# Moving exponent bits and tile-norm chains to GpSimd, and 128 more columns per block to VectorE, in a fused attention and expert kernel

## The chip, the cores and the metric

The kernel runs on one core of a Trainium2 chip. The metric is the device time of one execution in microseconds, the median of three runs. Five engines work from their own instruction queues: TensorE (PE in the profile), VectorE (DVE), ScalarE (ACT), GpSimd (POOL), and SyncE (SP), which here only issues transfers. They meet at semaphores: an instruction waits until a counter has reached a value.

## The reference

For each of 4 batches of 1024 tokens and 16 heads of 8 dimensions the scores are formed once. Then, for each of 16 "wavelengths", they are scaled by a squared cosine, go through a softmax over the keys and weigh the values; the 16 results are averaged with weights. (The cosine of the tiny Kerr term is taken as 1 where a check at run time finds the scores small enough.) After the output projection and a residual come a layer norm, a routed layer of 8 experts (top 2 of 9, exact Gelu), a residual and a second layer norm:

```python
def wl_step(acc, wl):
    m = cpm[None, :, None, None]
    scores = jnp.einsum('bhqd,bhkd->bhqk', Q * m, K * m) * SCALE
    scores = scores * jnp.cos(KERR * scores * scores)
    attn = jax.nn.softmax(scores, axis=-1)
    return (acc + jnp.einsum('bhqk,bhkd->bhqd', attn, V) * iw, None)
x = _layernorm(x + attention(x)); x = _layernorm(x + experts(x))
```

## The kernel before

**The main stream.** There are 64 heads, counted `n` through all batches, and 16 wavelengths for each; one wavelength of one head is called a wave here (w0 to w15). The scores of a head are 128 partitions x 8192 columns (8 key tiles of 1024). ScalarE makes `exp(scale * scores)` of a wave into one of two `ring` slots (L694). For the eight odd waves of a head ("short" waves, `WAVES`) it leaves out the last 1536 columns (`EARLY_COLS`, `LATE_COLS`, L84). VectorE makes those by bit arithmetic, one block for each odd wave (blocks 0 to 7 for w1, w3 ... w15).

**A block** has three stages. The biased bits: score times a scale plus an offset, as an integer, in `vprobs` (L952 on VectorE for blocks 0, 1, 4 and 7; L643 on GpSimd for the blocks of `POOL_BLOCKS`, 2, 3, 5 and 6). Then `exponents` masks out mantissa and power (L955, L956). Then `polynomials` runs three two-operand passes (L961, L962, L964). `vexp_step` counts VectorE's steps, `pool_bits` those of GpSimd. `blocks_of` (L966) sets the order: at wave index `at` of a head VectorE does one stage of block `(at + 3) // 2`, so at w13 to w15 it makes block 0 and the exponents of block 1 of the next head.

**TensorE** takes a wave when ScalarE has filled it: `weigh_values` (L772) multiplies ring columns with the values `vh` (L797), and for a short wave VectorE's columns with `vlast`, the scaled values of the last two key tiles (L804, L812), then frees the slot (`slot_free`). ScalarE may start wave w+2 when TensorE has freed wave w. Before w0 of a head TensorE also waits for `vh_ready` (L787): the head's values must have been loaded and scaled. Between waves TensorE does the score matmuls of the next head (L746, L754, L765), the transposes of the sums (L822), and the work of a 128-token tile.

**Heads in pairs.** The first 16 heads ("early") have no tile work. After that each pair of heads, an even one (`part=1`) and an odd one (`part=2`), carries one tile of the previous batch: in the even head the projection, the first norm, the transposed norm (`tile_transpose`, L837, which TensorE does after w11), the router and the hidden layer (`tile_slice`, after w12 to w15); after w3 of the odd head the Gelu on ScalarE (L726); in the odd head the second matmuls (`tile_part_two`), `add_experts` and the second norm (`tile_finish`, L1040). There are 24 such pairs. A norm (`layer_norm`, L480) is bn_stats, bn_aggr, a chain of 11 dependent operations on one column (L490 to L496: add epsilon, a seed, three Newton steps) and a scaling (L498), all on VectorE.

**GpSimd** (`pool_main`, L655): for head n it copies the head's scales (L635), makes the bits of four blocks, then waits for the buffer of the head before last, loads the values of head n+1 (`put_values`, L617, a transfer of its own queue) and scales them (L623), which counts `vh_ready`. That comes after block 6, that is around w9 of head n. It also stores finished tiles (`store_tile`).

**SyncE** (`sync_main`, L575) loads the queries and keys of the heads and the tile's inputs and weights, in one written order.

Of the kernel before, what the change touches and what calls it, by code (L numbers as in the profile page):

```python
# [27 lines left out]
P = 128  # L28
# [49 lines left out]
POOL_BLOCKS = (2, 3, 5, 6)  # L78
# [5 lines left out]
EARLY_COLS, LATE_COLS = 1536, 1536  # L84
VCOLS = max(EARLY_COLS, LATE_COLS)
VTILES = 2
assert VCOLS <= VTILES * S - HALF
# [9 lines left out]
def build(nc, x, wq, bq, wk, bk, wv, bv, wo, bo, pm, iw, rw, rb, w1, w2, out):  # L97
# [9 lines left out]
    with ctx:  # L107
# [55 lines left out]
        pool_scale = tile_small[:, 78:78 + 2 * POOL_WAVES].rearrange("p (a w) -> p a w", a=2)  # L163
# [19 lines left out]

        scale_step, probe_step, pool_probe = sem("scale_step"), sem("probe_step"), sem("pool_probe")
# [57 lines left out]
        def pool_setup(pool):  # L242
            for started in (peak_made, probs_ready, tr_full,
                            tr_read, att_made, att_stored, gen_scores, gen_tr, ff_x1, ff_gelu, ff_expert,
                            ff_added, ff_stored, tile_x1_made, tile_parts, tile_added, tile_out_free, tile_logits_made):
                pool.sem_inc(started, START)
# [48 lines left out]
        def tensor_setup(pe):  # L295
# [62 lines left out]
            for k in range(KT):  # L358
                shifted_tile(pe, 0, k)

        def vector_setup(dve):
# [90 lines left out]
            for k in range(KT):  # L452
                copy_scores(dve, 0, k)
# [26 lines left out]
        def layer_norm(then, src, dst, nt, views, dve):  # L480
# [18 lines left out]
            return last  # L499

# [45 lines left out]
        def store_att(sp, b):  # L546
# [25 lines left out]
        tile_step, tile_done, tile_stored, tile_out_free = (  # L572
            sem("tile_step"), sem("tile_done"), sem("tile_stored"), sem("tile_out_free"))

        def sync_main(sp):  # L575
            with sp.Fori(1, H + 1) as m:
                sp.wait_ge(sc_full, USES * m)
                load_head(sp, m)
            sp.wait_ge(sc_full, USES * (H + 1))
# [7 lines left out]
            def tile_loads(i, ahead):  # L587
# [5 lines left out]
                load_weights(sp, w1_cols, 1)  # L593
                if ahead:
                    m = 2 * (i + FIRST_PAIR) + 2
                    sp.wait_ge(sc_full, USES * m)
                    load_head(sp, m)
# [3 lines left out]
                if ahead:  # L601
                    sp.wait_ge(sc_full, USES * (m + 1))
                    load_head(sp, m + 1)
                for k in range(2):
                    sp.wait_ge(tile_parts, 4 * i + k + 1 + START)
                    load_weights(sp, w2_cols, k + 2)

            for b in range(1, B):
# [6 lines left out]
                tile_loads(b * KT - 1, b < B - 1)  # L615

        def put_values(pool, n, buf):  # L617
            pool.dma_start(vh[:, buf, :, VAT:VAT + D],
                           v_dram[bass.ds(n // H, 1), :, bass.ds(n % H, 1)].rearrange("o p i t d -> p (o i t) d")).then_inc(v_loaded, 16)
# [6 lines left out]
        def copy_values(pool, n, buf):  # L626

            pool.wait_ge(slot_free, W * (n - 1) + SLOTS)
            put_values(pool, n, buf)

        def head_bits(pool, n, buf, stored=None, cols=LATE_COLS):
# [6 lines left out]
            for block in POOL_BLOCKS:  # L638
                pool.wait_ge(sc_free, USES * (n + 1))
                pool.wait_ge(slot_free, SLOTS + W * n + WAVES[block - VBUFS] + 1)  # L640
                pool.wait_ge(vexp_step, share(n, block))
                apart(pool)
                nc.gpsimd.tensor_scalar(vprobs[:, block % VBUFS, 0:cols].bitcast(I32),  # L643
                                        scores[:, buf, KT - VTILES:KT, :].rearrange("p k s -> p (k s)")[:, S * VTILES - cols:S * VTILES],
                                        pool_scale[:, buf, WAVES[block] - POOL_FIRST:WAVES[block] - POOL_FIRST + 1], BITS_AT_ZERO, ALU.mult, ALU.add).then_inc(pool_bits, 1)
                if stored is not None and block == POOL_BLOCKS[1]:
                    store_tile(pool, stored)

        def store_tile(pool, i):
            pool.wait_ge(tile_done, i + 1)  # L650
            pool.dma_start(out_tiles[bass.ds(i, 1)].rearrange("o p e -> p (o e)"), tile_out[:, :]).then_inc(tile_stored, 16)
            pool.wait_ge(tile_stored, 16 * (i + 1))
            pool.sem_inc(tile_out_free, 1)

        def pool_main(pool):  # L655
            pool.sem_inc(slot_free, SLOTS)
            all_stored(pool)
            put_values(pool, 0, 0)
            head_bits(pool, 0, 0, cols=EARLY_COLS)
            put_values(pool, 1, 1)  # L660
            head_bits(pool, 1, 1, cols=EARLY_COLS)
            copy_values(pool, 2, 0)
            with pool.Fori(1, FIRST_PAIR) as i:
                head_bits(pool, 2 * i, 0, cols=EARLY_COLS)
                copy_values(pool, 2 * i + 1, 1)
                head_bits(pool, 2 * i + 1, 1, cols=EARLY_COLS)
                copy_values(pool, 2 * i + 2, 0)

            def pair_bits(i, stored=None, last=False):
                n = 2 * (i + FIRST_PAIR)  # L670
                head_bits(pool, n, 0, stored)
                copy_values(pool, n + 1, 1)
                head_bits(pool, n + 1, 1)
                if not last:
                    copy_values(pool, n + 2, 0)
            last_tile = PAIRS - FIRST_PAIR - 1
            pair_bits(0)
            with pool.Fori(1, last_tile) as i:
                pair_bits(i, i - 1)
            pair_bits(last_tile, last_tile - 1, True)  # L680
            store_tile(pool, last_tile)
# [75 lines left out]

# [869 lines left out]
```

## Time and profile before

| | |
|---|---|
| median of 3 runs | 6828.77 us (6828.11 to 6829.66) |
| the profiled execution | 6827.7 us, span 6826.1 us |
| ScalarE busy | 6652.5 us, 97% |
| VectorE busy | 6088.1 us, 89% |
| TensorE busy | 6052.6 us, 89%, mean granted clock 0.957 |
| GpSimd busy | 643.2 us, 9% |

Busy is the time in which an engine ran an instruction; idle time of an engine that is not the bound costs nothing. In the timeline a row is: start (us from the span's start), duration, engine, line, operation, tiles, count, and in brackets the idle time just before with what ended it. In the groups a row is: line, engine, operation, tiles, shapes, count, busy us, mean ns of one, idle us before it with releasers.

### The profile page before, as it was taken

The numbers are of one execution on the slowest core, as the hardware profiler recorded it, in microseconds if no ns is written. First come the engines' busy times: TensorE is split into PE (matmuls) and PEld (weight loads), VectorE is DVE, ScalarE is ACT, GpSimd is POOL, SyncE is SP. The second block draws the span as 40 slices with busy tenths as digits, with TensorE's granted clock in tenths as the row PEclk, the third lists the DMA queues.
The fourth block names the chain that finished last, engine by engine and source line by source line (L and its number), as shares of the span: only waits on it lengthen the run. The fifth ranks groups of instructions, "written<-read, shape, count | busy, mean of one in ns | idle before, by whom it ended". The sixth has DMA issues, their size and how long they took to land.

```text
span 6826.1 us, 123341 instructions
## 1 busy us (share of the span) xinstructions
PE 6052.6 (89%) x48068; PEld 2279.4 (33%) x48068; DVE 6088.1 (89%) x6716; ACT 6652.5 (97%) x1209; POOL 643.2 (9%) x568
## 2 busy tenths in 40 slices
PE   7888888888889899889898998989899898989988
PEld 3222222222333333333333333333333333333335
DVE  8888888888999999999999999999999999999983
ACT  6999999999999999999999999999999999999993
POOL 1011101101101100000001011000001000010000
PEclk8999999999999999999999999999999999999999
DMA  2000000000101001000010010010010100100101
GB/s 62 3 4 5 5 3 5 5 3 5 34 22 31 19 29 30 17 29 28 23 31 24 22 31 19 29 31 19 28 31 20 30 27 20 31 22 26 30 17 35
DMA packets 60503, 150.88 MB, mean 22 GB/s; under 512 B 11168, under 2 KB 27424, under 8 KB 59680
## 3 DMA queue, kind: packets, MB, share of 16 engines
q1 hardware_dynamic: 52960, 136.89, 6.4%
q0 software_dynamic: 2816, 3.68, 0.7%
q8 instruction: 436, 7.14, 0.4%
q10 hardware_dynamic: 4160, 2.10, 0.1%
q14 instruction: 131, 1.07, 0.1%
HBM read 132.14 MB, written 10.49 MB: 21 GB/s over the span
## 4 chain that ended last, share of the span: by engine, by line
ACT 48%; PE 30%; issue 14%; ACTq 5%; DVE 3%; POOL 0%; DVEq 0%; POOLq 0%
ACT ring L694 46%; PE pv L797 20%; ACTq L691 4%; PE sc L854 2%; PE pv L812 2%; PE tr L822 2%; PE sc L746 1%; PE sc L1406 1%; PE tr L1416 1%; ACT tile_h L726 1%; PE sc L765 1%; DVE ring L962 1%; ACTq L692 1%; ACT L726 0%; DVE rowmax L924 0%
## 5 line engine op out<-in xcount | busy, mean ns | idle before, releaser
L694 ACT ACTIVATE ring<-scores 128x6656 f32<-128x6656 f32 (+1 forms) x1023 | 6438.2, 6384 | 16.8 <-PE pv L797 10.4
L797 PE MATMUL pv<-ring,vh 128*32 128x512 f32 x29696 | 3956.9, 629 | 693.0 <-ACT ring L694 688.8
L797 PEld LDWEIGHTS pv<-ring,vh 128*32 128x32 f32 x29696 | 989.6, 114 | 3296.2 <-issue 2123.3
L804 PE MATMUL pv<-vpower,vlast 128*32 128x512 f32 x3072 | 974.0, 597 | 0.0
L643 POOL TENSOR_SCALAR vprobs<-scores,tile_small 128x1536 int32<-128x1536 f32 x256 | 395.7, 1546 | 5747.0 <-DVE vprobs L964 3245.3
L964 DVE SCALAR_TENSOR_TENSOR vprobs<-ring,vprobs 128x1536 f32<-128x1536 f32 x512 | 900.1, 1758 | 17.6
L961 DVE SCALAR_TENSOR_TENSOR vprobs<-ring,vprobs 128x1536 f32<-128x1536 f32 x512 | 897.3, 1753 | 19.7 <-issue 10.3
L962 DVE SCALAR_TENSOR_TENSOR ring<-ring 128x1536 f32<-128x1536 f32 x512 | 896.3, 1751 | 0.0
L924 DVE TENSOR_REDUCE rowmax<-sc 128x1 f32<-128x1024 f32 x512 | 601.4, 1216 | 67.9 <-PE sc L746 65.6
L934 DVE COPY scores<-sc 128x1024 f32<-128x1024 f32 (+1 forms) x512 | 601.3, 1215 | 14.3 <-PE sc L765 13.9
L955 DVE TENSOR_SCALAR ring<-vprobs 128x1536 int32<-128x1536 int32 x512 | 511.6, 999 | 20.8 <-POOL vprobs L643 9.9
L812 PE MATMUL pv<-vprobs,vlast 128*32 128x512 f32 x3072 | 529.3, 592 | 0.0
L956 DVE TENSOR_SCALAR vpower<-vprobs 128x1536 int32<-128x1536 int32 x512 | 486.4, 950 | 0.0
L822 PEld LDWEIGHTS tr<-fold,numer 128*128 128x128 f32 x3072 | 371.6, 191 | 323.1 <-issue 321.4
L822 PE MATMUL tr<-fold,numer 128*128 128x64 f32 x3072 | 424.3, 281 | 0.8 <-DVE numer L977 0.8
L977 DVE COPY numer<-pv 128x512 f32<-128x512 f32 x384 | 263.3, 686 | 173.8 <-PE pv L812 134.1
L746 PE MATMUL sc<-kt_,qt 8*128 8x512 f32 x2048 | 336.5, 643 | 25.0 <-DVE rowmax L924 24.9
L765 PE MATMUL sc<-qt,kt_ 9*128 9x512 f32 x2048 | 304.5, 645 | 1.8 <-DVE scores L934 1.3
L952 DVE TENSOR_SCALAR vprobs<-scores,scales_log 128x1536 int32<-128x1536 f32 (+1 forms) x256 | 259.0, 1012 | 7.8 <-DVE tile_z L1004 6.9
L984 DVE RECIPROCAL recip<-tr 128x48 f32<-128x48 f32 (+1 forms) x192 | 80.7, 420 | 198.0 <-PE tr L822 198.0
L804 PEld LDWEIGHTS pv<-vpower,vlast 128*32 128x32 f32 x3072 | 241.7, 111 | 0.0
L812 PEld LDWEIGHTS pv<-vprobs,vlast 128*32 128x32 f32 x3072 | 125.5, 110 | 314.6 <-issue 314.6
(179 smaller groups left out, 2821.6 us busy)
## 6 DMA issues: line engine op xcount, KB each, us to landing
tile_w<-in_L_ffn_w SPq DMA_DIRECT2D x192, 512.0 KB, 3.8
qt<-q_scratch SPq DMA_DIRECT2D x256, 36.0 KB
kt_<-k_scratch SPq DMA_DIRECT2D x256, 36.0 KB
ring<-in_L_ffn_w SPq DMA_DIRECT2D x2, 2048.0 KB, 10.5
ring<-in_L_attn_x ACTq DMA_DIRECT2D x4, 512.0 KB, 7.6
q_scratch<-ring SPq DMA_DIRECT2D x4, 512.0 KB, 5.2
k_scratch<-ring SPq DMA_DIRECT2D x4, 512.0 KB, 5.6
v_scratch<-ring SPq DMA_DIRECT2D x4, 512.0 KB, 5.4
```

Source lines behind the costliest of these rows:

```text
L694: nc.scalar.activation(ring[:, i % SLOTS, 0:cols], scores[:, bass.ds(n % 2, 1), :, :].rearrange("p o k s -> p (o k s)")[:, 0:cols], ACT.Ex ...
L797: last = nc.tensor.matmul(sums(g, begin, min(end, edge)), vh[:, buf, kt, window], ring[:, w % SLOTS, begin:min(end, edge)], start=(first a ...
L804: nc.tensor.matmul(sums(g, begin, end), vlast[:, buf, kt - KT + VTILES, 0, window], vpower[:, at, begin - edge:end - edge], start=False, s ...
L812: last = nc.tensor.matmul(sums(2 * qh + kt % 2, begin, end), vlast[:, buf, kt - KT + VTILES, 1, window], vprobs[:, at, begin - edge:end - ...
L822: last = nc.tensor.matmul(tr[:, 0, at * 2 * VC:(at + 1) * 2 * VC], numer[:, blk * P:(blk + 1) * P], fold[:, :], start=True, stop=True)
L924: nc.vector.tensor_reduce(rowmax[:, t:t + 1], sc[:, t % 2, :], axis=AX.X, op=ALU.max).then_inc(sc_free, 1)
L934: nc.vector.tensor_copy(scores[:, bass.ds(m % 2, 1), k, :].rearrange("p o s -> p (o s)"), sc[:, use % 2, :]).then_inc(sc_free, 1)
L955: nc.vector.tensor_scalar(mant.bitcast(I32), bits, MANTISSA, ONE, ALU.bitwise_and, ALU.bitwise_or).then_inc(vexp_step, 1)
L956: nc.vector.tensor_scalar(vpower[:, at, 0:cols].bitcast(I32), bits, EXPONENT, None, ALU.bitwise_and).then_inc(vexp_step, 1)
L961: nc.vector.scalar_tensor_tensor(probs, mant, EXP2_GAMMA, probs, ALU.add, ALU.mult).then_inc(vexp_step, 1)
L962: nc.vector.scalar_tensor_tensor(mant, mant, EXP2_ALPHA, mant, ALU.add, ALU.mult).then_inc(vexp_step, 1)
L964: nc.vector.scalar_tensor_tensor(probs, mant, EXP2_BETA, probs, ALU.add, ALU.mult).then_inc(vexp_step, 1)
```

## The change

- `POOL_BLOCKS` is now (0, 1, 2, 3, 5, 6): GpSimd makes the bits of blocks 0 and 1 too. VectorE keeps those of 4 and 7. The bits of blocks 0 and 1 of head n+1 are made at the end of head n (`pool_head`).
- All short waves leave 1664 columns to VectorE instead of 1536.
- Of the two tile norms VectorE keeps the statistics (`tile_stats`) and the scaling (`tile_scaled`); the 11 steps between are GpSimd's (`pool_norm`). VectorE works through `polynomials` between the two.
- The values are loaded by SyncE, a head earlier than they are used (`values_behind`); GpSimd scales them (`scale_values`) as the first thing of `pool_head(n)`. The finished tile is stored by SyncE.
- In the first head the score tiles use more PSUM banks (`first_place`). The last tile's second norm and the tail's residual sums stand before the last copy of the sums.

```diff
-POOL_BLOCKS = (2, 3, 5, 6)
+POOL_BLOCKS = (0, 1, 2, 3, 5, 6)
-EARLY_COLS, LATE_COLS = 1536, 1536
+EARLY_COLS, LATE_COLS = 1664, 1664
...
+        def tile_stats(then, src, dve):
+            then(nc.vector.bn_stats(t_norm[0][:, 0, :], src))
+            apart(dve)
+            nc.vector.bn_aggr(t_norm[1][:, 0, :], t_norm[0][:, 0, :]).then_inc(norm_stats, 1)
+        def tile_scaled(src, dst, i, which, dve):
+            dve.wait_ge(pool_norm_step, POOL_NORM_STEPS * (2 * i + which + 1))
+            return nc.vector.tensor_scalar(dst, src, t_norm[1][:, 0, 0:1], t_norm[3][:, 0:1], ALU.subtract, ALU.mult)
...
+        def values_behind(sp, n):
+            sp.wait_ge(slot_free, W * (n - 1) + SLOTS)
+            apart(sp)
+            load_values(sp, n)
...
+        def block_bits(pool, n, buf, block, cols):
+            pool.wait_ge(sc_free, USES * (n + 1))
+            if not (isinstance(n, int) and n == 0 and block < VBUFS):
+                read = W * n + WAVES[block - VBUFS] if block >= VBUFS else W * (n - 1) + WAVES[block - VBUFS]
+                pool.wait_ge(slot_free, SLOTS + read + 1)
+            if not (isinstance(n, int) and n == 0 and block == 0):
                 pool.wait_ge(vexp_step, share(n, block))
...
+        def pool_head(pool, n, buf, cols=LATE_COLS, ahead=None, i=None, part=0, more=True):
+            scale_values(pool, n, buf)
+            if more:
+                head_scales(pool, n + 1, 1 - buf)
+            for block in POOL_BLOCKS[VBUFS:]:
+                block_bits(pool, n, buf, block, cols)
+            if part == 1:
+                pool_norm(pool, i, 0)
+            for block in POOL_BLOCKS[:VBUFS]:
+                if more:
+                    block_bits(pool, n + 1, 1 - buf, block, cols if ahead is None else ahead)
+                if part == 2 and block == 0:
+                    pool_norm(pool, i, 1)
+        def pool_norm(pool, i, which):
+            var_, y_, t_ = t_norm[2:]
+            pool.wait_ge(norm_stats, 2 * i + which + 1)
...
+            def then(ins):
+                ins.then_inc(pool_norm_step, 1)
+                counted[0] += 1
+                pool.wait_ge(pool_norm_step, base + counted[0])
                 apart(pool)
...
+            then(nc.gpsimd.tensor_scalar(var_, t_norm[1][:, :, 1], EPS, None, ALU.add))
+            then(nc.gpsimd.tensor_scalar(y_.bitcast(I32), var_.bitcast(I32), -0.5, RSQRT_SEED, ALU.mult, ALU.add))
+            for _ in range(3):
+                then(nc.gpsimd.tensor_scalar(t_, y_, y_, var_, ALU.mult, ALU.mult))
+                then(nc.gpsimd.tensor_scalar(t_, t_, -0.5, 1.5, ALU.mult, ALU.add))
+                then(nc.gpsimd.tensor_scalar(y_, t_, y_, None, ALU.mult))
...
             elif step == 1:
                 dve.wait_ge(tile_y, i + 1)
                 then(nc.vector.tensor_tensor(tile_z[:, :], tile_z[:, :], tr[:, 1, P:2 * P], ALU.add))
-                layer_norm(then, tile_z[:, :], tile_x1[:, :], 1, t_norm, dve).then_inc(tile_x1_made, 1)
+                tile_stats(then, tile_z[:, :], dve)
...
+                if at == 14 and part == 2:
+                    dve.wait_ge(tile_added, i + 1 + START)
+                    tile_stats(then, tile_z[:, :], dve)
                 if at == 1 and carried:
                     normalise(dve, n - 1, NF // 2 - 1)
                 if at:
                     blocks_of(dve, n, at, cols, more, ahead)
...
+                if at == 10 and part == 1:
+                    tile_scaled(tile_z[:, :], tile_x1[:, :], i, 0, dve).then_inc(tile_x1_made, 1)
...
-                if at == 15 and part == 2:
+                if at == 15 and part == 2 and more:
                     tile_finish(dve, i, then)
```

## Rows read from the trace of the kernel before

**Rows 1.** The page: span and busy share of the engines.
```profile
span 6826.1 us, 123341 instructions
...
PE 6052.6 (89%) x48068; PEld 2279.4 (33%) x48068; DVE 6088.1 (89%) x6716; ACT 6652.5 (97%) x1209; POOL 643.2 (9%) x568
```

**Rows 2.** Groups by line and shape, ScalarE, whole span.
```profile
L694 ACT ACTIVATE ring<-scores 128x8192 f32<-128x8192 f32 x391 | 2747.0, 7026 | 11.4 <-PE pv L797 10.4
L694 ACT ACTIVATE ring<-scores 128x6656 f32<-128x6656 f32 x392 | 2251.1, 5743 | 5.3 <-PE pv L812 5.1
```

**Rows 3.** Busy time by stretch, one pair of heads with a tile.
```profile
core 0: us, PE busy (x) PEld busy (x) DVE busy (x) ACT busy (x) POOL busy (x), PEclk, DMA share, GB/s
1811.00:2018.50 207.50, 187.79 (x1525) 72.45 (x1526) 193.55 (x219) 207.45 (x36) 19.28 (x17) 0.97 0.09 26
```

**Rows 4.** Groups by line, VectorE, whole span.
```profile
L964 DVE SCALAR_TENSOR_TENSOR vprobs<-ring,vprobs 128x1536 f32<-128x1536 f32 x512 | 900.1, 1758 | 17.6
...
L955 DVE TENSOR_SCALAR ring<-vprobs 128x1536 int32<-128x1536 int32 x512 | 511.6, 999 | 20.8 <-POOL vprobs L643 9.9 <-issue 2.1
...
L952 DVE TENSOR_SCALAR vprobs<-scores,scales_log 128x1536 int32<-128x1536 f32 (+1 forms) x256 | 259.0, 1012 | 7.8 <-DVE tile_z L1004 6.9 <-DVE scores L934 0.2
```

**Rows 5.** Groups by line, GpSimd, whole span.
```profile
L643 POOL TENSOR_SCALAR vprobs<-scores,tile_small 128x1536 int32<-128x1536 f32 x256 | 395.7, 1546 | 5747.0 <-DVE vprobs L964 3245.3 <-PE pv L812 2501.6
```

**Rows 6.** Timeline of an early head: TensorE ends w1, GpSimd starts block 2's bits.
```profile
1090.47 1.03 PE L812 MATMUL pv<-vprobs,vlast 128*32 128x512 f32 x6
...
1091.80 1.55 POOL L643 TENSOR_SCALAR vprobs<-scores,tile_small 128x1536 int32<-128x1536 f32 x1 [36.84 <-PE pv L812]
```

**Rows 7.** Line 623 on its own, GpSimd: durations ns min/median/max.
```profile
L623 POOL TENSOR_SCALAR vlast<-vh x128: 250/404/1867, 61.8 to 6544.0; 128x16 f32<-128x16 f32 x128
```

**Rows 8.** Timeline, GpSimd: value scaling in an even and an odd head.
```profile
1963.45 0.57 POOL L623 TENSOR_SCALAR vlast<-vh 128x16 f32<-128x16 f32 x2 [3.04 <-DMA vh<-v_scratch]
...
2069.58 2.51 POOL L623 TENSOR_SCALAR vlast<-vh 128x16 f32<-128x16 f32 x2 [2.68 <-DMA vh<-v_scratch]
2072.04 1.79 POOL L635 COPY tile_small<-scales_log 128x9 f32 x1
```

**Rows 9.** Timeline, VectorE: beside the later of these, and the first norm.
```profile
1962.87 0.15 DVE L490 TENSOR_SCALAR tile_small<-tile_small 128x1 f32<-128x1 f32 x1
...
1965.05 0.35 DVE L498 TENSOR_SCALAR tile_x<-tile_z,tile_small 128x128 f32<-128x128 f32 x1
...
2070.23 1.75 DVE L962 SCALAR_TENSOR_TENSOR ring<-ring 128x1536 f32<-128x1536 f32 x1
2072.01 1.76 DVE L964 SCALAR_TENSOR_TENSOR vprobs<-ring,vprobs 128x1536 f32<-128x1536 f32 x1
```

**Rows 10.** Timeline, even head: TensorE's w12, ScalarE's w14.
```profile
1968.89 3.64 PE L797 MATMUL pv<-ring,vh 128*32 128x512 f32 x32 [2.17 <-ACT ring L694]
...
1974.39 7.02 ACT L694 ACTIVATE ring<-scores 128x8192 f32<-128x8192 f32 x1
```

**Rows 11.** Busy time by stretch, after TensorE's wait for the Gelu (columns as rows 3).
```profile
2023.00:2029.80 6.80, 4.18 (x20) 0.99 (x24) 6.73 (x6) 6.80 (x2) 0.00 (x0) 0.50 0.01 2
```

**Rows 12.** Timeline, even to odd head: w15's end, w0, VectorE's last pass, ScalarE's w1.
```profile
1991.88 1.03 PE L812 MATMUL pv<-vprobs,vlast 128*32 128x512 f32 x6
...
1994.83 3.64 PE L797 MATMUL pv<-ring,vh 128*32 128x512 f32 x32
...
1993.12 1.76 DVE L964 SCALAR_TENSOR_TENSOR vprobs<-ring,vprobs 128x1536 f32<-128x1536 f32 x1
...
1993.88 12.66 ACT L694 ACTIVATE ring<-scores 128x6656 f32<-128x6656 f32 x2
```

**Rows 13.** Timeline, odd to even head: w0, VectorE's last pass, ScalarE's w2.
```profile
2101.40 5.34 PE L797 MATMUL pv<-ring,vh 128*32 128x512 f32 x32 [2.43 <-ACT ring L694]
...
2097.67 1.76 DVE L964 SCALAR_TENSOR_TENSOR vprobs<-ring,vprobs 128x1536 f32<-128x1536 f32 x1
...
2106.89 7.01 ACT L694 ACTIVATE ring<-scores 128x8192 f32<-128x8192 f32 x1
```

**Rows 14.** Timeline, TensorE in the tail, after the last wave.
```profile
6687.24 1.12 PE L1422 MATMUL pv<-ident,att 128*128 128x128 f32 x4 [5.73 <-DVE att L996]
```

More of the change, by code:

```diff
@@ L601, in tile_loads @@
                 if ahead:
+                    values_behind(sp, m)
                     sp.wait_ge(sc_full, USES * (m + 1))
@@ L606, in tile_loads @@
                     load_weights(sp, w2_cols, k + 2)
+                sp.wait_ge(tile_done, i + 1)
+                apart(sp)
+                sp.dma_start(out_tiles[bass.ds(i, 1)].rearrange("o p e -> p (o e)"), tile_out[:, :]).then_inc(tile_stored, 16)
             for b in range(1, B):
@@ L657, in pool_main @@
             all_stored(pool)
[L658 to L669, printed above, removed]
-                n = 2 * (i + FIRST_PAIR)
[L671 to L681, printed above, removed]
+            head_scales(pool, 0, 0)
+            for block in POOL_BLOCKS[:VBUFS]:
+                block_bits(pool, 0, 0, block, EARLY_COLS)
+            pool_head(pool, 0, 0, EARLY_COLS)
+            pool_head(pool, 1, 1, EARLY_COLS)
+            with pool.Fori(1, FIRST_PAIR - 1) as i:
+                pool_head(pool, 2 * i, 0, EARLY_COLS)
+                pool_head(pool, 2 * i + 1, 1, EARLY_COLS)
+            pool_head(pool, H - 2, 0, EARLY_COLS)
+            pool_head(pool, H - 1, 1, EARLY_COLS, LATE_COLS)
+            last_tile = PAIRS - FIRST_PAIR - 1
+            with pool.Fori(0, last_tile) as i:
+                n = 2 * (i + FIRST_PAIR)
+                pool_head(pool, n, 0, i=i, part=1)
+                pool_head(pool, n + 1, 1, i=i, part=2)
+            pool_head(pool, NH - 2, 0, i=last_tile, part=1)
+            pool_head(pool, NH - 1, 1, i=last_tile, part=2, more=False)
         def scalar_main(act):
@@ L756, in broadcast_rowmax, with first_place, first_shifted, first_copy @@
             last.then_inc(sc_full, 1)
+        def first_place(k):
+            return sc_banks[1 - k % 2] if k < 2 else (pv_bank, tr_bank, sc_banks[1], sc_banks[0], pv_bank, tr_bank)[k - 2]
+        def first_shifted(pe, k):
+            pe.wait_ge(sc_free, ROW_USE + 1 + max(k - 3, 0))
+            if k == 2:
+                pe.wait_ge(peak_step, 2)
+            for half in range(2):
+                first = (2 * (k % 2) + half) * (P // GROUPS)
+                cols = slice(half * HALF, (half + 1) * HALF)
+                last = nc.tensor.matmul(first_place(k)[:, cols], head_k[first:first + ROWS, k * P:(k + 1) * P],
+                                        head_q[first:first + ROWS, cols], start=True, stop=True)
+            last.then_inc(sc_full, 1)
+        def first_copy(dve, k):
+            dve.wait_ge(sc_full, ROW_USE + 1 + k + 1)
+            nc.vector.tensor_copy(scores[:, 0, k, :], first_place(k)).then_inc(sc_free, 1)
         def shifted_tile(pe, m, k):
@@ L797, in weigh_values @@
                         last = nc.tensor.matmul(sums(g, begin, min(end, edge)), vh[:, buf, kt, window], ring[:, w % SLOTS, begin:min(end, edge)],
-                                                start=(first and k == 0), stop=(final and k == CK - 1 and (g == 0 or not owned)))
+                                                start=(first and k == 0), stop=(final and k == CK - 1 and not (owned and streamed(g))))
                     if end > edge:
@@ L1053, in vector_head @@
                     normalise(dve, n, at // 6 - 1)
+                if at + 1 == W and not more:
+                    tile_finish(dve, i, then)
+                    tail_residuals(dve)
                 if at + 1 == W or FILL_OF[at] != FILL_OF[at + 1]:
```

83 lines of the change are left out of this document (45 added, 38 removed).

## The prediction

> **What bounds the kernel now.** I read the page first: the span is 6826.1 us and ScalarE is busy for 97% of it [rows 1]. Then ScalarE's groups by shape: a full wave takes 7026 ns and a short one 5743 ns, and all of them together waited some 17 us [rows 2]. So the waves follow each other without a gap, and every microsecond taken from a wave is gained as long as nobody makes ScalarE wait. A stretch of one pair with a tile says how far the others are from that: of 207.50 us ScalarE is busy 207.45, VectorE 193.55, TensorE 187.79 and GpSimd 19.28 [rows 3]. Last I read the timelines at the places that the change touches, for the slack there. ScalarE starts wave w+2 only when TensorE has freed wave w. After w0 of an even head TensorE ends at 2101.40 + 5.34 = 2106.74 and ScalarE starts w2 at 2106.89 [rows 13]: 0.15 us of slack. The kernel is bound by ScalarE, with TensorE close behind it at the joints between heads.
>
> The sum is made against the profiled execution, 6827.7 us, which is 1.1 us under the median of the runs, well inside the 0.2% that a measurement of this kernel can tell from no change.
>
> **Columns.** A column costs ScalarE (7026 - 5743) / 1536 = 0.835 ns [rows 2]; 128 fewer on 512 short waves give 0.107 us x 512 = **-54.7 us**. This is the whole direct gain.
>
> **VectorE.** Its passes take 1758, 999 and 1012 ns for 1536 columns [rows 4]; at most in proportion, 128 more columns cost 3 x 0.147 + 2 x 0.083 = 0.61 us a block, 9.7 us in the 16 blocks of a pair. It loses four of the bit passes (4 x 1.01 = 4.0 us) and two chains of 11 steps, each 1965.05 - 1962.87 = 2.2 us [rows 9]. Net +1.3 us a pair against 207.50 - 193.55 = 13.95 us of idle time [rows 3]: VectorE's work by itself costs nothing, the cover is ScalarE's stream.
>
> **TensorE's columns.** Each short wave gets one more pair of 128-column multiplications in each of two places. A round of 512 columns takes 3.64 us / 8 = 0.46 us [rows 12], so 0.1 us to 0.4 us a wave; I take 0.1, nearest to the proportion. TensorE has 20 us idle in a pair.
>
> **GpSimd's bits** take 1546 ns [rows 5], 1.67 us with 1664 columns in proportion, and start 0.30 us after TensorE's release (1091.80 against 1090.47 + 1.03) [rows 6]. As bits alone they are hidden. What they sit in front of is not: `scale_values(n)`, which counts `vh_ready`, is now queued behind block 1's bits of head n, and these wait until TensorE has freed w15 of head n-1. Before, `vh_ready` came around w9 of the head before. Now TensorE's w0 of every head waits for: the end of w15, 0.30, 1.67, and two scalings. These two take 0.57 us undisturbed [rows 8], but VectorE's two bit passes on the same bits start at the same moment and a GpSimd operation can be held up behind each, so 0.6 us to 2.3 us.
>
> **How GpSimd's small operations go beside VectorE.** The same scaling takes 250 ns at least and 1867 at most [rows 7]. In the odd head the two take 2.51 us and the scale copy 1.79 [rows 8]: the copy starts at 2072.04, 0.03 us after VectorE's third pass, and ends at 2073.83, 0.06 after it [rows 9]. So during `polynomials` one small operation gets through per pass, at its end. `pool_norm` is 11 operations, each waiting for the one before, and VectorE runs `polynomials` just then: three get done in three passes, 8 are left. Such an operation alone takes 0.25 us; with its hand-over 0.32 (two scalings not waiting for each other, [rows 8]) to 0.55 (0.25 + 0.30). I take 0.41, as GpSimd waits only for itself: 8 x 0.41 = 3.3 us (2.6 to 4.4) after `polynomials` end.
>
> VectorE does not lose by it in the trace: its second and third pass start 1.78 us apart with a GpSimd operation ending between them [rows 9], against 1.75 us for a pass. The Trainium skill, page "SBUF — State Buffer", section "SBUF: two separate sides", says that the shared port pair is an exclusive lock held for a whole instruction by whoever starts first. By that rule VectorE would be held up too, by 0.25 us for each of the 3 operations in each of 2 chains of 24 pairs, some 36 us of VectorE's time, an estimate; that would still lie inside its idle time, so the sum goes by the rows.
>
> **The four places where ScalarE is made to wait, per pair.**
> A. *First norm.* In the even head TensorE does `tile_transpose` after w11 and before w12. VectorE's chain used to begin at 1962.87 [rows 9]. Now: chain handed over at about 1963.1, `polynomials` 5.6 us (3 x 1.76 and 8%), 8 steps, the scaling 0.45, the transpose 0.33: TensorE is free at 1972.9 instead of taking w12 at 1968.89 [rows 10]. After such a wait it runs at half clock (granted 0.50 for 6.8 us after the Gelu's wait [rows 11]), so w12 takes about 5.3 us, as at [rows 13], not 3.64. It ends at 1978.2; ScalarE would start w14 at 1974.3 [rows 10]. Stall 3.9 (1.5 to 5.0: few steps at full clock, slow steps at half).
> B. *The slack used up.* TensorE's work from w12's end to w15's (tile slices, transposes, three waves) is packed: 1992.91 - 1972.53 = 20.4 us [rows 10, 12], 20.7 with the longer waves. From w14's start to that of the next head's w1 ScalarE needs 1993.88 - 1974.39 = 19.5 [rows 10, 12]. With both starts now tied to TensorE, stall 1.2 (0.3 to 1.5).
> C. *Even to odd head.* w15 ends at 1991.88 + 1.03 = 1992.91, VectorE's block 0 at 1994.88 [rows 12], with two longer blocks some 2.3 us after w15. Then 0.30, 1.67, 0.6 to 2.3: w0 starts 4.9 to 6.6 us after w15, where it started 1.9 after [rows 12], and ends at 8.5 to 10.2. ScalarE, which starts w1 when w15 is freed, would start w2 5.65 later. Stall 4.0 (2 to 6).
> D. *Odd to even head.* w15 ends at 2098.97 and block 0 at 2099.43 [rows 13], now 2100.0. GpSimd does the second chain between block 0's bits and block 1's: 8 steps, 3.3, to 2103.3; bits to 2105.3; scalings to 2105.9 or 2107.6. w0, at half clock already before the change [rows 13], takes 5.3 and ends at 2111.2 to 2112.9 against ScalarE's 2106.8. Stall 5.3 (2.2 to 7.3, the low end at full clock).
>
> A to C have 24 places each, D 23: 24 x (3.9 + 1.2 + 4.0) + 23 x 5.3 = **+340 us**.
>
> **The rest.** Among the early heads VectorE is ahead, so w0 starts 1.2 us late by the same chain without the norm (0.30 + 1.67 + 1.6 against 2.43 [rows 13]), inside a slack of 1.8 unless a half clock falls on it: 0.5 us at 16 joints, **+8** (0 to 30). The values' and tiles' transfers go from GpSimd's queue to SyncE's; they are queued behind waits for w15, q/k loads, weight loads and `tile_done`, but each is needed tens of microseconds later: 0. The opening: faster score copies, but `vh_ready` after block 0's whole chain: 0 (-4 to +4). The tail: the last norm and residual sums leave a path on which TensorE waits 5.73 us [rows 14]: **-3** (-5.7 to 0).
>
> Sum: 6827.7 - 54.7 + 340 + 8 - 3 = **7118 us**, slower by 4.2%. The low ends of all four give 6.0 us a pair, some 6915 us; the high ends 19.8 us, some 7250.
>
> **Rivals.**
> 1. *The joints come in time: faster.* If the two scalings slip in ahead of VectorE's bit passes and TensorE's w0 starts at most 1.8 us late at full clock, and the chain ends inside `polynomials` (11 steps in 5.6 us, 0.5 us each with no hold-up), no wave waits and the gain stands: 6828 - 55 - 3 = 6770 us. For: 0.32 us a step [rows 8]. Against: the hold-up in [rows 8, 9] and the order of the queue. It decides at 1.8 us of lateness. Chance 0.10.
> 2. *The chain is cheap, the hand-over is not.* With no hold-up beside `polynomials`, A falls to 0.3, B to 0.8, D to about 2, C stays near 3.5: 6.6 x 24 - 50, 6937 us. For: VectorE's passes are pipelined. Against: [rows 7, 8]. Chance 0.18.
> 3. *Half clock spreads.* If the longer waits put most w0 and w12 at half clock, and the steps take 0.55 us, the high ends hold: about 7250 us. Chance 0.08.
> 4. *The stalls just cancel the gain* (2.3 us a pair): 6828 us. Chance 0.03.
> My forecast, stalls at A, C and D of several microseconds each: chance 0.61.
>
> The range that holds 8 in 10 takes the forecast with its bounds and most of rival 2: 6890 to 7220 us. Faster by over 0.2% 0.10, within 0.2% 0.04, slower 0.86.
>
> **What would show it.** Right: ScalarE's short waves at about 5.64 us, with idle time on ScalarE of ten or more microseconds a pair put down to TensorE's L797; TensorE waiting on GpSimd's vlast (`vh_ready`) before w0 of every head and on VectorE's `tile_scaled` after w11; `pool_norm` operations of 1.7 us while `polynomials` run and 0.25 otherwise; VectorE waiting for the last chain step. Wrong: ScalarE still packed, or its idle time put down to VectorE's blocks (then VectorE became the bound, and the sum was made in the wrong place), or `vh_ready` early.

## The result and the profile after

The changed kernel takes 7309.9 us (median of four runs, 7307.5 to 7313.0) against 6828.4 us: a ratio of 1.0704, 95% interval 1.0691 to 1.0717. The profiled execution has a span of 7305.6 us, 479.5 more than before. The page after, span and busy share:

```profile
span 7305.6 us, 128385 instructions
...
PE 6118.3 (84%) x50116; PEld 2484.9 (34%) x50116; DVE 6147.5 (84%) x6060; ACT 6613.3 (91%) x1209; POOL 1201.4 (16%) x1136
```

ScalarE does less work and is busy for 91% instead of 97% [rows 1]: it waits. Its waves by shape, after (busy, mean ns, idle before them):

```profile
L744 ACT ACTIVATE ring<-scores 128x8192 f32<-128x8192 f32 x391 | 2747.3, 7026 | 486.3 <-PE pv L869 482.8
L744 ACT ACTIVATE ring<-scores 128x6528 f32<-128x6528 f32 x392 | 2208.9, 5635 | 13.6 <-PE pv L884 13.6
```

A short wave is 108 ns shorter [rows 2], 55.3 us over 512. Nearly all of the idle time stands before full waves and ends with TensorE. Who waits for whom, after (us in total, times, longest):

```profile
ACT ring L744 <- PE pv L869: 520.3, 101, 13.2
PE pv L869 <- POOL vlast L655: 402.2, 64, 16.1
```

So TensorE waits before the w0 of all 64 heads for GpSimd's scaled values. A joint is the change from one head to the next, a stall is a time in which ScalarE waits between two waves; A to D are the places of the prediction. The odd-to-even joint (D), after, first GpSimd, then VectorE:

```profile
3518.26 1.76 POOL L704 TENSOR_SCALAR tile_small<-tile_small 128x1 f32<-128x1 f32 x1 [2.72 <-DVE tile_small L506]
3520.19 1.61 POOL L705 TENSOR_SCALAR tile_small<-tile_small 128x1 int32<-128x1 int32 x1 [0.16 <-POOL tile_small L704]
3521.98 1.91 POOL L707 TENSOR_SCALAR tile_small<-tile_small 128x1 f32<-128x1 f32 x1 [0.18 <-POOL tile_small L705]
3524.04 0.19 POOL L708 TENSOR_SCALAR tile_small<-tile_small 128x1 f32<-128x1 f32 x1 [0.15 <-POOL tile_small L707]
...
3527.04 0.28 POOL L709 TENSOR_SCALAR tile_small<-tile_small 128x1 f32<-128x1 f32 x1 [0.17 <-POOL tile_small L708]
3527.70 1.65 POOL L675 TENSOR_SCALAR vprobs<-scores,pool_scale 128x1664 int32<-128x1664 f32 x1 [0.38 <-POOL tile_small L709]
3529.44 2.13 POOL L655 TENSOR_SCALAR vlast<-vh 128x16 f32<-128x16 f32 x2
```
```profile
3529.46 1.05 DVE L1027 TENSOR_SCALAR ring<-vprobs 128x1664 int32<-128x1664 int32 x1 [5.19 <-POOL vprobs L675]
3530.44 1.01 DVE L1028 TENSOR_SCALAR vpower<-vprobs 128x1664 int32<-128x1664 int32 x1
```

TensorE and ScalarE at the same joint, one line of each engine's timeline:

```profile
3531.71 5.64 PE L869 MATMUL pv<-ring,vh 128*32 128x512 f32 x32 [8.85 <-POOL vlast L655]
```
```profile
3537.49 7.03 ACT L744 ACTIVATE ring<-scores 128x8192 f32<-128x8192 f32 x1 [6.75 <-PE pv L869]
```

Three steps of the chain take 1.6 to 1.9 us beside `polynomials`, the other eight go from 3524.04 to 3527.32, then come the bits and two scalings of 2.13 us together, about as long as VectorE's two bit passes beside them. The chain of cause is the forecast one. Then w0 takes 5.64 us where the sum had 5.3. TensorE's granted clock there, with the same for w0 from even to odd (where the sum had the full clock), w12 of an even head and a wave that waited for nothing:

```profile
core 0: us, PE busy (x) PEld busy (x) DVE busy (x) ACT busy (x) POOL busy (x), PEclk, DMA share, GB/s
3531.70:3537.30 5.60, 5.59 (x33) 1.29 (x33) 5.51 (x4) 0.00 (x0) 0.06 (x1) 0.64 0.05 13
3418.10:3424.20 6.10, 6.10 (x33) 1.40 (x33) 5.37 (x3) 0.00 (x0) 1.73 (x1) 0.59 0.00 0
3386.10:3391.10 5.00, 5.00 (x34) 1.17 (x33) 3.38 (x5) 0.43 (x1) 0.00 (x0) 0.71 0.00 0
3361.70:3365.30 3.60, 3.60 (x36) 1.41 (x38) 3.60 (x5) 3.60 (x1) 0.00 (x0) 1.00 0.00 0
```

After each of these waits TensorE runs at 1.2 GHz for most of one wave and then at 2.4 again. From the second head on w0 takes 4.9 to 6.2 us (5.6 to 5.9 in the mean by kind of head) and w12 of the even heads 5.0 to 6.5, against 3.64 undisturbed. The first norm (A), VectorE and then TensorE, after:

```profile
3375.88 0.18 DVE L506 BATCH_NORM_AGGREGATE tile_small<-tile_small 128x2 f32<-128x6 f32 x1
...
3385.31 0.34 DVE L510 TENSOR_SCALAR tile_x<-tile_z,tile_small 128x128 f32<-128x128 f32 x1 [3.70 <-POOL tile_small L709]
```
```profile
3385.71 0.47 PE L911 MATMUL tr<-ident,tile_x 128*128 128x128 f32 x1 [7.06 <-DVE tile_x L510]
```

VectorE itself stands still for 3.70 us there, and TensorE's transposition behind it for 7.06.

Where ScalarE's time went, as the sum over the trace of the gaps between its successive waves, less the same sum before the change:

| place | forecast, us | measured, us |
|---|---|---|
| early heads, before w2 (15) | 8 | 39 |
| A, before w14 of even heads (24) | 94 | 136 |
| B, before w15 of even heads and w0, w1 of odd ones | 29 | 16 |
| before w6 of odd heads (24), after the Gelu's place | 0 | 12 |
| C, before w2 of odd heads (24) | 96 | 157 |
| D, before w2 of even heads (24) | 122 | 167 |
| other | 0 | 3 |

That is 530 against 349. With -54.4 us from the second head on (the rest of the 55.3 lies in the first), +1.6 of opening and +2.1 of tail it gives the 479.5.

### The profile page after: what moved, and what is told of

Same layout as the page of the kernel before. It is cut to its first block, busy times and chain, and to the rows that moved or that the text cites. A ratio compares the mean times of both kernels' runs of the same rounds, so it can differ in the third digit from the quotient of the medians.

```text
span 7305.6 us, 128385 instructions
## 1 busy us (share of the span) xinstructions
PE 6118.3 (84%) x50116; PEld 2484.9 (34%) x50116; DVE 6147.5 (84%) x6060; ACT 6613.3 (91%) x1209; POOL 1201.4 (16%) x1136
## 4 chain that ended last, share of the span: by engine, by line
PE 34%; DVE 23%; ACT 18%; issue 12%; POOL 9%; ACTq 2%; DVEq 1%; POOLq 0%; DMA 0%; SPq 0%
PE pv L869 22%; ACT ring L744 17%; DVE ring L1034 5%; DVE scores L1006 5%; DVE vprobs L1033 4%; POOL vprobs L675 2%; PE tr L894 2%; DVE vprobs L1036 2%; PE sc L796 2%; DVE rowmax L996 2%; PE sc L926 2%; POOL vlast L655 2%; POOL tile_small L707 2%; PE pv L884 2%; DVE vpower L1028 1%
## 5 line engine op out<-in xcount | busy, mean ns | idle before, releaser
L744 ACT ACTIVATE ring<-scores 128x6528 f32<-128x6528 f32 (+1 forms) x1023 | 6399.1, 6330 | 537.4 <-PE pv L869 520.3
L869 PE MATMUL pv<-ring,vh 128*32 128x512 f32 (+1 forms) x29696 | 4028.8, 635 | 935.4 <-ACT ring L744 532.9
L675 POOL TENSOR_SCALAR vprobs<-scores,pool_scale 128x1664 int32<-128x1664 f32 x384 | 634.8, 1653 | 5645.9 <-DVE vprobs L1036 4885.5
L1036 DVE SCALAR_TENSOR_TENSOR vprobs<-ring,vprobs 128x1664 f32<-128x1664 f32 x512 | 968.8, 1892 | 17.7
L876 PE MATMUL pv<-vpower,vlast 128*32 128x512 f32 (+1 forms) x4096 | 974.7, 515 | 0.0
L1033 DVE SCALAR_TENSOR_TENSOR vprobs<-ring,vprobs 128x1664 f32<-128x1664 f32 x512 | 965.7, 1886 | 8.6
L1034 DVE SCALAR_TENSOR_TENSOR ring<-ring 128x1664 f32<-128x1664 f32 x512 | 964.7, 1884 | 0.0
L1027 DVE TENSOR_SCALAR ring<-vprobs 128x1664 int32<-128x1664 int32 x512 | 524.4, 1024 | 187.1 <-POOL vprobs L675 181.2
L884 PE MATMUL pv<-vprobs,vlast 128*32 128x512 f32 (+1 forms) x4096 | 545.6, 512 | 0.0
L1028 DVE TENSOR_SCALAR vpower<-vprobs 128x1664 int32<-128x1664 int32 x512 | 520.9, 1017 | 0.0
L938 PEld LDWEIGHTS sc<-tile_w,tile_h 128*128 128x128 f32 x1536 | 178.8, 192 | 66.6 <-issue 41.1
```

Of the source, the lines that this page charges most:

```text
L744: nc.scalar.activation(ring[:, i % SLOTS, 0:cols], scores[:, bass.ds(n % 2, 1), :, :].rearrange("p o k s -> p (o k s)")[:, 0:cols], ACT.Ex ...
L869: last = nc.tensor.matmul(sums(g, begin, min(end, edge)), vh[:, buf, kt, window], ring[:, w % SLOTS, begin:min(end, edge)], start=(first a ...
L876: nc.tensor.matmul(sums(g, begin, end), vlast[:, buf, kt - KT + VTILES, 0, window], vpower[:, at, begin - edge:end - edge], start=False, s ...
L884: last = nc.tensor.matmul(sums(2 * qh + kt % 2, begin, end), vlast[:, buf, kt - KT + VTILES, 1, window], vprobs[:, at, begin - edge:end - ...
L1028: nc.vector.tensor_scalar(vpower[:, at, 0:cols].bitcast(I32), bits, EXPONENT, None, ALU.bitwise_and).then_inc(vexp_step, 1)
L1033: nc.vector.scalar_tensor_tensor(probs, mant, EXP2_GAMMA, probs, ALU.add, ALU.mult).then_inc(vexp_step, 1)
```

## The experiments

All ratios are to the kernel before. Unless a text says otherwise nothing of the computation is left out.

**Is a third of it the clock?** Products of constants fill TensorE's wait (here ahead of `vh_ready`; in the second kernel also ahead of `tile_transpose`):

```diff
             if w == 0:
+                if not (isinstance(n, int) and n in (0, NH - 1)):
+                    pe.wait_ge(sc_free, USES * (n + 1))
+                    if joint is not None:
+                        pe.wait_ge(*joint)
+                    for _ in range(KEEP[kind]):
+                        nc.tensor.matmul(slot_of(0)[:, 0:P], ident[:, :], wo_sb[:, :], start=True, stop=True)
                 pe.wait_ge(vh_ready, n + 1)
```

> The changed kernel with matrix products of constants put between w15 of a head and w0 of the next, into a score slot that is free then (28 of 128x128 in early heads and from even to odd, 56 from odd to even, about 0.13 us each by the hidden layer's); they fill the wait for the scaled values and nothing reads them. The waits themselves stay. Theory (about 2 us of each joint is TensorE at half clock after its wait): w0 takes 3.65 us instead of 5.6 to 5.9 and the joints' stalls fall by about 2.0 us each, 61 times: 7310 - 122 = 7188 us. w12 of the even heads, left alone, stays at 5.8 us. Rival (w0 is slow for another reason, such as the scaled values or its weight loads): w0 and the time unchanged, 7310 us.

7354.2 us, ratio 1.0769 (1.0751 to 1.0787). w0 took 3.64 us behind the products, but I had put in too many of them: from odd to even TensorE came to w0 10.28 us after ScalarE's w0, instead of 6.51. As a price it says nothing; as to the clock it agrees.

> The changed kernel with matrix products of constants that nothing reads between w15 and w0, fewer than in the first such kernel, where they ran about 0.23 us each and past the wait: 18 in early heads, 19 from even to odd, 38 from odd to even, and 30 before the first norm's transposition. The waits themselves stay as they are. Theory (the half clock after each wait costs about 2 us there): w0 and w12 take 3.65 us, the stalls fall by 2.0 us at 61 joints and by 2.1 us before w14 of 24 even heads: 7310 - 172 = 7138 us. Rival (the length of w0 doesn't carry through to the next waves): unchanged, 7310 us.

7121.6 us, ratio 1.0428 (1.0410 to 1.0445): 188 us less than the changed kernel, with every wait still there. Even to odd, TensorE:

```profile
3335.29 4.41 PE L867 MATMUL sc<-wo_sb,ident 128*128 128x128 f32 x38
3339.99 3.64 PE L877 MATMUL pv<-ring,vh 128*32 128x512 f32 x32 [0.29 <-POOL vlast L657]
```
```profile
3338.70:3343.20 4.50, 4.21 (x41) 1.78 (x40) 4.46 (x4) 0.56 (x1) 2.95 (x3) 1.00 0.04 2
```

The second fence is the clock's: 1.00 across the end of the wait. The stalls fall to 9.6 (early), 78 (A), 113 (C) and 116 us (D). At the joints w0 still starts 4.5 (early), 6.5 and 8.9 us after w15's end, as in the changed kernel; what went is the length of w0. Only before w12 TensorE also starts some 0.4 us sooner, 10 us in all. The half clock's price is thus some 180 to 188 us, shown by removing it nearly alone.

**The place of the scalings.** `scale_values(n + 1)` goes behind block 6's bits of head n:

```diff
-            scale_values(pool, n, buf)
...
             for block in POOL_BLOCKS[VBUFS:]:
                 block_bits(pool, n, buf, block, cols)
+            if more:
+                scale_values(pool, n + 1, 1 - buf)
...
+            scale_values(pool, 0, 0)
```

> The changed kernel with one move: the two scalings of a head's values are issued right after block 6's bits of the head before, so that they stand no longer behind blocks 0 and 1 (and chain 2) on GpSimd. Nothing is left out. Theory (the hand-over is late only because the scalings come last): the three stalls at head joints go, 14 x 2.60 us of the early heads, 24 x 6.51 from even to odd, 23 x 7.04 from odd to even, 354 us in all; TensorE's w0 takes about 3.65 us again instead of 5.6 to 5.9; the stall of about 5.5 us before w14 of the even heads (the first norm) stays: 7310 - 354 = 6956 us. Rival (chain 2 also holds back block 1's powers, which w3 then waits for): 23 stalls of about 3 us reappear near w3 to w5 of even heads, about 7025 us. Rival (the place doesn't matter, the 2.1 us of the scalings block whatever stands behind them): above 7200 us.

7064.6 us, ratio 1.0345 (1.0328 to 1.0363), 245 us less. TensorE's wait for the scaled values is left once, at the opening, and the stalls of the early heads and at C are gone. At D the second possibility came true: 104 us of stall appear before w4 of the even heads (4.4 us in the median), and VectorE waits 5.21 us there for block 1's bits, which stand behind the chain. A stays at 143 us. The stall before w4 is not the chain's alone, though: it is there, for another reason, in the version without the chain on GpSimd that combines both edits.

**The norms.** Both whole on VectorE again (`layer_norm` in place of `tile_stats`, `pool_norm` and `tile_scaled`):

```diff
-                tile_stats(then, tile_z[:, :], dve)
+                layer_norm(then, tile_z[:, :], tile_x1[:, :], 1, t_norm, dve).then_inc(tile_x1_made, 1)
...
```

> The changed kernel with both tile norms whole on VectorE again, as before the change; six blocks of bits, 1664 columns and the scalings' late place stay. Nothing is left out. Theory: the stall before w14 of the even heads (5.5 us and some 0.4 more about it, 24 times, about 142 us) goes; the odd-to-even joint keeps its late scalings but loses the chain, so it falls from 7.04 toward the 2.6 to 4 us of a joint without a chain (23 x 3 to 4.4, 69 to 101 us): 7067 to 7100 us. Rival (the chain costs nothing of its own at the odd-to-even joint, since the scalings alone make it late): 7310 - 142 = 7168 us. Rival (VectorE can't carry the chains beside the longer blocks): no gain, about 7310 us.

7083.3 us, ratio 1.0370 (1.0353 to 1.0387), 227 us less: A falls to 9 us in sum (before w12 and w14), D from 167 to 81, C (147) and the early heads (39.5) stay. So the chain is nearly all of A and half of D. Then both edits at once:

> Both at once: scalings right after block 6's bits of the head before, both norms whole on VectorE; six blocks and 1664 columns stay. Nothing is left out. Theory: all stalls at joints and before w14 go, what is left is the time before less the shorter ScalarE waves (512 x 0.108 = 55.3 us) plus the opening and the tail (about +4): 6828.4 - 55.3 + 4 = 6777 us, faster than both. Rival (VectorE, with 128 more columns in each of 8 blocks, is full): stalls in the pairs before other waves, 6830 us or more.

6892.6 us, ratio 1.0093 (1.0077 to 1.0110). My theory fell short by 115 us, and 111 of them are one stall, before w4 of even heads. VectorE and TensorE at that joint:

```profile
3152.45 1.04 DVE L1025 TENSOR_SCALAR ring<-vprobs 128x1664 int32<-128x1664 int32 x1 [1.32 <-POOL vprobs L675]
...
3159.79 1.89 DVE L1031 SCALAR_TENSOR_TENSOR vprobs<-ring,vprobs 128x1664 f32<-128x1664 f32 x1 [2.10 <-issue]
...
3165.33 2.35 DVE L994 TENSOR_REDUCE rowmax<-sc 128x1 f32<-128x1024 f32 x2
```
```profile
3166.60 3.21 PE L794 MATMUL sc<-kt_,qt 8*128 8x512 f32 x8 [2.17 <-DVE rowmax L994]
```

VectorE waits 1.32 us for block 1's bits, does the norm, loses 2.10 us at its loop's back edge (the jump to the next pair) and comes late to the row maxima, for which TensorE's next score tiles wait ahead of w2. That wait is 2.17 us, and here too the half clock adds to it: from 3166.60 to 3174.00 the granted clock is 0.54, and in the mean over 23 pairs the score tiles and w2 take 8.6 us, against 5.4 in the kernel before. So of the 4.9 us more comes from the clock after the wait than from the wait.

**Order or amount?** In even heads `reduce_max` is moved ahead of block 1's polynomials:

```diff
-                if at == 0:
+                if at == 0 and part != 1:
                     blocks_of(dve, n, at, cols, more, ahead)
...
+                if at == 0 and part == 1:
+                    blocks_of(dve, n, at, cols, more, ahead)
...
```

> The version with early scalings and both norms on VectorE (6893 us), with one more move: in an even head's first step VectorE takes the two row maxima of the next head's first score tiles ahead of block 1's polynomials instead of behind them. Nothing is left out. Theory (the 115 us that this version stands above 6777 us are 23 stalls of 4.9 us before w4 of even heads: block 1's bits, which GpSimd begins only after block 0's polynomials, and the second norm make VectorE late, its row maxima come behind block 1's polynomials, and TensorE's next score tiles wait for them ahead of w2): these stalls go, 6893 - 113 = 6780 us, 0.7% below the kernel before. Rival (VectorE is simply full in the pairs, 196.8 us of 211.7): the wait moves to block 1's own powers in w3 or further on, 6840 us or more.

6896.4 us, ratio 1.0101 (1.0084 to 1.0117). The rival holds: the stall moved to w7 (103 us). VectorE is short of time here, not in the wrong order.

> The version with the row maxima first and one edit in the tail: SyncE issues the loads of the last rows ahead of its wait for the last tile, and waits for that tile's store at the very end. Nothing is left out. Theory (the tail is 153.2 us from ScalarE's last wave to the end in the changed kernel, 151.1 before, because the residual sums, moved into the last head, wait 4.6 us there for loads that SyncE issues late): 148 to 151 us, so 2 to 5 us less than the version without the edit. Rival (the wait lies beside TensorE's last waves and costs nothing): within 1 us of it.

The edit puts SyncE's loads of the last rows ahead of its wait for `tile_done`. 6895.2 us, 1.0094 (1.0078 to 1.0111): not to be told from the version without it by the time, but the trace's tail is 148.0 us against 151.4, as the theory has it.

> The version with the row maxima first, but with only the four blocks 2, 3, 5 and 6 of bits on GpSimd, as before the change, so that blocks 0 and 1 are VectorE's again (4 x about 1.05 us more of VectorE per pair, and no wait for GpSimd's bits, 1.3 us and more, at the joints); 1664 columns stay. Nothing is left out. Theory (the longer columns fit without the two moved blocks: VectorE has 197 + 4 us to do in a pair of about 206): within 10 us of 6780 us. Rival (the two blocks are what pays for the columns): VectorE's 201 us and its order leave no slack at the joints, 24 pairs lose 2 us or more each, 6830 us or more.

`POOL_BLOCKS = (2, 3, 5, 6)`: 6970.6 us, 1.0206 (1.0189 to 1.0223), 74 us over six blocks. The stall before w7 of even heads (4.6 us) was there with six blocks too (4.4); new are 3.1 us before w11 of odd heads, 72 us in all. The moved blocks do pay for a part of the longer columns.

**Sooner bits.** `block_bits` no longer waits for `vexp_step`; VectorE waits for its own last polynomial instead:

```diff
-                pool.wait_ge(vexp_step, share(n, block))
...
+                    dve.wait_ge(vexp_step, base)
```

> The version with early scalings and both norms on VectorE (6893 us), in which GpSimd's bits of a block wait only for the buffer that they fill and no longer for the polynomials of the block before (VectorE waits for its own polynomials itself before it reuses the mantissas). Nothing is left out. Theory (VectorE is short of time from w15 of an odd head to w7 of the even one, where the stall only moved when the order was changed, and its 1.33 us of waiting for block 1's bits are part of that shortage): the stall of 4.9 us falls by 1.3 us, 23 times: 6893 - 30 = 6863 us. Rival (something else sets the stall): 6893 us; rival (bits beside the polynomials slow them): above 6893 us.

7151.7 us, ratio 1.0475 (1.0458 to 1.0493): 259 us more, the last rival. GpSimd's bits now start beside VectorE's polynomials:

```profile
1067.34 1.87 DVE L1033 SCALAR_TENSOR_TENSOR ring<-ring 128x1664 f32<-128x1664 f32 x1
...
1068.69 2.04 POOL L673 TENSOR_SCALAR vprobs<-scores,pool_scale 128x1664 int32<-128x1664 f32 x1 [19.30 <-PE pv L880]
1069.24 3.23 DVE L1035 SCALAR_TENSOR_TENSOR vprobs<-ring,vprobs 128x1664 f32<-128x1664 f32 x1
```

The bits begin inside L1033, and the next pass, L1035, takes 3.23 us instead of 1.89: 1.34 more, nearly the 1.49 for which GpSimd still runs. 262 of the 512 third passes take over 2.1 us, each with bits begun before it, and the bits 2414 ns in the mean for 1654. The wait that I took for over-strict keeps the two engines apart. Two more versions carry the sooner bits, and their times mix this in:

> As the version with the sooner bits, but the second norm's chain is on GpSimd, behind block 1's bits, and VectorE scales the tile only in the next even head's step 1, so that nothing waits for the chain; the first norm is on VectorE. Nothing is left out. Theory (the second norm's 3.4 us of VectorE at this joint are the rest of the shortage): the stall of 4.9 us falls by 1.3 for the bits and by about 2.9 for the norm (3.4 less the statistics that stay), 23 times: 6893 - 97 = 6796 us, 0.5% below the kernel before. Rival (the chain, beside the polynomials, or the moved scaling costs VectorE as much): 6860 us.

7055.8 us (1.0330, 1.0312 to 1.0347): neither value; with the bits at 2617 ns it doesn't test the norm.

> As the version with the second norm late, with 1536 columns again in the paired heads (1664 only in the 16 early ones). Nothing is left out. Theory (the pairs are bound by VectorE at 1664 columns and by ScalarE at 1536): if the second norm late leaves no stall, this one loses 48 heads x 8 x 0.108 = 41 us against it, about 6837 us; if it leaves stalls of more than 1.7 us a pair, this one is the faster. Against the kernel before: 16 x 8 x 0.108 = 13.8 us less, plus about 4 of opening and tail: 6818 us.

6879.4 us (1.0072, 1.0056 to 1.0089), likewise without a verdict.

**Again with the bits behind the polynomials.** The second norm's chain goes behind block 1's bits, and VectorE scales that tile in the next pair's first head:

```diff
-                if part == 2 and block == 0:
+                if part == 2 and block == 1:
                     pool_norm(pool, i, 1)
...
-                if at == 15 and part == 2 and more:
-                    tile_finish(dve, i, then)
+                if at == 1 and part == 1 and not (isinstance(i, int) and i == 0):
+                    tile_finish(dve, i - 1, then)
```

> Early scalings, first norm on VectorE, second norm's chain on GpSimd behind block 1's bits with VectorE's scaling of the tile in the next even head's step 1; each block's bits wait for the polynomials of the block before, as in the changed kernel. 1664 columns, nothing is left out. Theory (the sooner bits alone made the last two versions slow, by holding up VectorE's last polynomial, 3.2 us for 1.89; without them VectorE gains about 2.9 us at each odd-to-even joint over the version with both norms on it): 6893 - 23 x 2.9 = 6826 us. Rival (the chain's steps hold VectorE up too, or its late scaling does): 6893 us or more.

6797.5 us, ratio 0.9953 (0.9939 to 0.9966): the one version at the full 1664 columns that beats both kernels, the kernel before by 0.5%, and 29 us faster than expected. Its full waves:

```profile
L744 ACT ACTIVATE ring<-scores 128x8192 f32<-128x8192 f32 x391 | 2746.9, 7025 | 28.0 <-PE pv L869 26.0
```

28.0 us of waiting instead of 486.3. VectorE's 2.1 us at the back edge went too, which I hadn't reckoned with.

> The version with early scalings and both norms on VectorE (6893 us), 1664 columns in the 16 early heads and 1536 in the 48 paired ones. Nothing is left out. Theory (the 4.9 us that VectorE is late at odd-to-even joints come with the columns: some 3.5 blocks of 0.6 us each, and half of the joint's slack): the stall goes or nearly so, 6828.8 - 13.8 (16 x 8 x 0.108 us of shorter waves) + 4 of opening and tail = 6819 us. Rival (the stall comes with the two moved blocks, whose bits VectorE waits for at the joint, and not with the columns): the stall stays at 3 us or more and the time is 6890 us or more.

6858.6 us, ratio 1.0045 (1.0031 to 1.0058). The stall before w4 is 3.4 us in the median (59 us in sum, half of the 111), and the time lies between the two theories. VectorE comes to the row maxima 0.9 us sooner after ScalarE's w0, so the columns are a part of its lateness; TensorE's wait for them is 2.2 us as before, but the score tiles and w2 behind it take 7.4 us in the mean instead of 8.6, with less of them at half clock.

> As the version with the second norm late and the bits behind the polynomials, with 1600 columns in the paired heads and 1664 in the early ones. Nothing is left out. Theory (VectorE is the bound of the pairs at 1664, ScalarE at 1536): VectorE gets about 0.3 us per block back, ScalarE loses 48 x 8 x 0.054 = 20.7 us; where the version at 1664 leaves a stall of more than about 0.9 us a pair this one is faster, at best 6777 + 21 = 6798 us. Rival (no stall is left at 1664): 21 us slower than that version.

6819.5 us, ratio 0.9987 (0.9978 to 0.9996), 22 us over the version at 1664 columns, as the rival says (21): with the hand-overs put right ScalarE bounds the pairs again, and the longer columns are worth what a column costs.

## Why the prediction was wrong

The sign and the four places were right, and the waits are those that it named; the size was not: +290 us forecast against +480 in the profiled execution, outside the range. By its own steps:

- **Columns, -54.7:** measured -55.3.
- **VectorE's and TensorE's columns, 0:** of the changed kernel's stalls only a part of A's is VectorE's lateness, as far as its trace shows. The rest was hidden behind the hand-overs; with these gone it showed, as a wait of 2.2 us and the half clock after it, 111 us.
- **C, "w0 ... ends at 8.5 to 10.2", 4.0 us: this step failed.** It took w0 at the full clock after a wait. w0 started 6.5 us after w15, at the top of the 4.9 to 6.6, since the scalings took 2.14 us, and w0 took 5.6 us in the mean instead of 3.64, at half clock for most of it. The stall was 6.6 us in the mean.
- **The early heads, +8:** the same omission. TensorE came 2.20 us late where I had 1.2, each w0 fell on the half clock (5.8 us in the median), and all 15 joints stalled by 2.6: +39.
- **D, 5.3:** the half clock was in the sum, the size wasn't enough: w0 took 5.9 us in the mean (up to 6.2) for 5.3 and started 8.9 us after w15, over the 6.9 to 8.6. The stall was 7.0 in the mean.
- **A, 3.9:** w12 at half clock was right (5.8 in the mean for 5.3), the eight steps after `polynomials` too: 3381.98 to 3385.27, 3.29 us for a forecast of 3.3. But VectorE came to the norm some 0.8 us later in the head than the sum had it: the aggregate ends at 3376.06, 4.9 us before ScalarE's w12 (3381.00), where the sum had 5.7. 5.7 of stall in the mean.
- **B, 1.2:** 16 us in the stretch that it speaks of, for 29. Another 12 us stand before w6 of the odd heads, where the sum had nothing, so the two together come near the forecast by luck. There w4, which follows the Gelu, takes 6.5 us in the median instead of 5.7.
- **The tail, -3:** +2.1. The residual sums do leave the path, but wait for loads that SyncE issues behind the last tile; the tail run shows 3.4 us for that order.
- **Transfers, 0:** right apart from that.

Of the 189 us short, the half clock is some 111: the run with busy waits removes 189 us of stalls, and the sum held 47 x 1.66 = 78 of them, in A and D. Tail and opening are 7. The 71 that are left, by subtraction, are the later starts and small items; no run prices them one by one. Rival 3 (the half clock spreads, 7250 us, 0.08) had the mechanism, and with it high ends that A, C and the early heads still passed; I had given it a low chance although [rows 11, 13] show half clock after a wait, and every wait that I forecast before a w0 was longer than the one of [rows 13].

The Trainium skill, page "SBUF — State Buffer", section "SBUF: two separate sides", has the rule that of VectorE and GpSimd the one that starts first keeps the shared port pair for its whole instruction. The sum set it aside by a row. For the chain's small steps the row held: VectorE's passes start 1.81 and 1.92 us apart with them and without. For bits of 1.65 us begun before a polynomial pass the run with sooner bits agrees with the rule, in 262 third passes.

## What to carry to other kernels

A hand-over that TensorE waits for cost its lateness here and then most of a wave at half clock: price both, at every joint where the wait is new. When work is moved to an idle engine, look at what it is put in front of in that engine's queue; here two scalings of 0.25 us each, behind 1.65 us of bits, cost more than the shorter waves gained, and moving that one call gave 245 us back. Put chains of small dependent steps where nobody waits for their end.

## What the runs showed of the hardware

- Filling TensorE's wait with products that nothing reads kept its granted clock at 1.00 and gave 188 us of 7310 back. A wait of 2.17 us, where no products filled it, was followed by 7.40 us at a granted clock of 0.54.
- GpSimd's bits beside VectorE's polynomials lengthen both: 1654 to 2414 ns and, for the third pass, 1892 to 2569 ns in the mean.
- VectorE lost about 2.2 us at its loop's back edge in three versions whose loop ends with the whole norm (48.1 us in 22 turns in the one with both edits). Others that end alike lost less: the kernel before 0.5 us (10.3 in 22), the one with four blocks as much (10.6 in 22), and the one with the row maxima first shows no such loss, nor do those with the second norm late. What decides it was not settled.
